# The first and last chunk of a selective scan cut from 1024 to 512 tokens, and the casts of W_in and W_out moved

## The edit

The first and the last chunk hold one section each, the three between them two, so there are 5 chunks and 1280 steps, 512 of them over 512 tokens. Ahead of the loop only `in 0` is left and behind it only `out 7`; `in 1` and `in 2` go beside the first chunk, `out 5` and `out 6` beside the last, the rest beside the middle three. In the short chunks the decay, both products, the scan and the sum work on 512 columns. The fp32 W_in is cast by 16 DMAs straight into SBUF that the scan uses later (the tiles of B and C, the two buffers of operands, the buffers of the state); `in 0` multiplies from there, and the bf16 weights are stored to HBM from there for the other phases. The loop begins only when these stores are done. The cast of W_out is issued at step 256. The quantization of w1 and w2 takes a piece every 7 steps in place of every 5. Cut to its core:

```diff
 SS = 1024
-NSS = L // SS
+LENGTH = [512, 1024, 1024, 1024, 512]
+NCH = len(LENGTH)
+FIRST = [sum(LENGTH[:_c]) // SEC for _c in range(NCH)]
+CHUNK = [_c for _c in range(NCH) for _ in range(LENGTH[_c] // SEC)]
+BCOL = [512, 0, 0, 0, 0]
...
-NU = NSS * G * NS
+NU = NCH * G * NS
...
-PROLOGUE = [("mod", 0), ("in", 0), ("in", 1)]
-CHUNKS = [[("in", 2), ("in", 3), ("mod", 1), ("in", 4)],
-          [("in", 5), ("in", 6), ("rs", 0), ("out", 0)],
-          [("in", 7), ("out", 1), ("out", 2)],
-          [("out", 3), ("out", 4), ("out", 5)]]
-EPILOGUE = [("out", 6), ("out", 7)]
-ORDER = PROLOGUE + [p for c in CHUNKS for p in c] + EPILOGUE
+PROLOGUE = [("mod", 0), ("in", 0)]
+
+STRETCHES = [(GU - 22, [("in", 1), ("in", 2)]), (22, []),
+             (3 * GU, [("in", 3), ("in", 4), ("mod", 1), ("in", 5), ("rs", 0), ("out", 0), ("in", 6),
+                       ("out", 1), ("out", 2), ("in", 7), ("out", 3), ("out", 4)]),
+             (10, []), (GU - 10, [("out", 5), ("out", 6)])]
+EPILOGUE = [("out", 7)]
+ORDER = PROLOGUE + [p for _n, ps in STRETCHES for p in ps] + EPILOGUE
...
-for _c in CHUNKS:
-    _all = [(p, i) for p in _c for i in range(phase_steps(p))]
-    for _u in range(GU):
-        BESIDE.append(_all[len(_all) * _u // GU:len(_all) * (_u + 1) // GU])
+for _n, _ps in STRETCHES:
+    _all = [(p, i) for p in _ps for i in range(phase_steps(p))]
+    for _u in range(_n):
+        BESIDE.append(_all[len(_all) * _u // _n:len(_all) * (_u + 1) // _n])
...
-PIECE_UNITS = 5
+PIECE_UNITS = 7
...
-    r_h = ring("r_h", 3, [128, SS], F32)
+    b_h = sb("b_h", [128, 3 * SS], F32)
+    r_h = [b_h[:, i * SS:(i + 1) * SS] for i in range(3)]
...
+    w_in0 = ([b_B16[:, i * PAIR:(i + 1) * PAIR] for i in range(6)] + [b_C16[:, i * PAIR:(i + 1) * PAIR] for i in range(6)]
+             + [r_g[i][:, 0:PAIR] for i in range(2)] + [b_h[:].bitcast(BF16)[:, i * PAIR:(i + 1) * PAIR] for i in range(2)])
...
-                if s == 0 and j % 4 == 0:
-                    sp.wait_ge(s_win[j // 4], 16)
-                load_w(W0[p] + j, win_bf[:, j * PAIR:(j + 1) * PAIR])
+                if s == 0:
+                    sp.wait_ge(s_win[j], 16)
+                    sp.dma_start(out=win_bf[:, j * PAIR:(j + 1) * PAIR], in_=w_in0[j]).then_inc(s_winst, 16)
+                else:
+                    if s == 1 and j == 0:
+                        sp.wait_ge(s_winst, 16 * G)
+                    load_w(W0[p] + j, win_bf[:, j * PAIR:(j + 1) * PAIR])
...
+        def load_BC(dst, row, c, q, t0, t1, done):
+
+            sp.dma_start(out=dst[:, 2 * q * SS:(2 * q + 2) * SS].rearrange("p (n t) -> p n t", t=SS)
+                         [:, :, BCOL[c] + t0:BCOL[c] + t1],
+                         in_=bc_hbm[c][row:row + 1, 2 * q:2 * q + 2, t0:t1].broadcast_to((128, 2, t1 - t0))
+                         ).then_inc(done[q], 16)
...
-        sp.wait_ge(s_bcst, 64)
+
+        sp.wait_ge(s_winst, 16 * G)
+        sp.wait_ge(s_bcst, 32)
         load_g(0)
...
+            if 160 <= u < 192 and u % 4 == 0:
+                if u == 160:
+                    sp.wait_ge(s_bcst, 64)
+                load_BC(b_B16, 0, 1, (u - 160) // 4, 0, SEC, s_B)
+                load_BC(b_C16, 1, 1, (u - 160) // 4, 0, SEC, s_C)
...
-            act.activation(ps_dA[u % 2][:], r_g[j % 2][:, 0:SS], AF.Exp, scale=c_A[:, g * NS + n:g * NS + n + 1]
+            t = LENGTH[j // G]
+            act.activation(ps_dA[u % 2][:, 0:t], r_g[j % 2][:, 0:t], AF.Exp, scale=c_A[:, g * NS + n:g * NS + n + 1]
                            ).then_inc(s_dA, 1)
...
-            dve.tensor_tensor(r_bt[u % 3][:], r_g[j % 2][:, SS:2 * SS], b_B16[:, n * SS:(n + 1) * SS], OP.mult
+            t = LENGTH[c]
+            o = n * SS + BCOL[c]
+            dve.tensor_tensor(r_bt[u % 3][:, 0:t], r_g[j % 2][:, t:2 * t], b_B16[:, o:o + t], OP.mult
                               ).then_inc(s_bt, 1)
...
-                dve.tensor_tensor_scan(r_h[u % 3][:], ps_dA[u % 2][:], r_bt[u % 3][:], st_h[:, col:col + 1],
+                t = LENGTH[u // GU]
+                dve.tensor_tensor_scan(r_h[u % 3][:, 0:t], ps_dA[u % 2][:, 0:t], r_bt[u % 3][:, 0:t], st_h[:, col:col + 1],
...
-                w = r_w[wl % 3]
+                w = w_in0[j] if s == 0 else r_w[wl % 3]
...
-        for j in range(3):
+        for j in range(8):
             load_mod(j, W0[("mod", 0)] + j)
-        for j in range(4):
-            pool.dma_start(out=win_bf[:, j * 4 * PAIR:(j + 1) * 4 * PAIR], in_=win[:, j * 4 * PAIR:(j + 1) * 4 * PAIR]
-                           ).then_inc(s_win[j], 16)
-            if j == 0:
-                for k in range(3, 8):
-                    load_mod(k, W0[("mod", 0)] + k)
-        pool.dma_start(out=wout_bf, in_=W_out).then_inc(s_wo, 16)
+        for j in range(G):
+            pool.dma_start(out=w_in0[j], in_=win[:, j * PAIR:(j + 1) * PAIR]).then_inc(s_win[j], 16)
...
+            if u == GU:
+                pool.dma_start(out=wout_bf, in_=W_out).then_inc(s_wo, 16)
...
-                pool.tensor_tensor(r_tmp[v % 4][:], r_h[v % 3][:], b_C16[:, n * SS:(n + 1) * SS], OP.mult
+                t = LENGTH[c]
+                o = n * SS + BCOL[c]
+                pool.tensor_tensor(r_tmp[v % 4][:, 0:t], r_h[v % 3][:, 0:t], b_C16[:, o:o + t], OP.mult
                                    ).then_inc(s_tmp, 1)
```

More of the change, by code:

```diff
@@ L72 @@
         EMPTIED += FILLS[_p[0]]
-        _w += LOADS[_p[0]]
+        _w += LOADS[_p[0]] if _p != ("in", 0) else 0
         _l += {"in": 2, "out": 1, "rs": 0}[_p[0]]
@@ L130, in build_program @@
     yg_hbm = scratch("yg_hbm", [NSEC, 128, G, SEC])
-    bc_hbm = scratch("bc_hbm", [NSS * 2, NS, SS])
-    g_hbm = scratch("g_hbm", [NSS, G, 128, 4, SS])
+    bc_hbm = [scratch(f"bc_hbm{c}", [2, NS, LENGTH[c]]) for c in range(NCH)]
+    g_hbm = [scratch(f"g_hbm{c}", [G, 128, 4, LENGTH[c]]) for c in range(NCH)]
     PREP_SRC = {"w1": w1T, "w2": w2T}
@@ L233, in build_program @@
     s_cast = sem("s_cast")
-    s_win = [sem(f"s_win{i}") for i in range(4)]
+    s_win = [sem(f"s_win{i}") for i in range(G)]
+    s_winst = sem("s_winst")
     s_wo = sem("s_wo")
@@ L307, in wait_used @@
     def wait_used(eng, wl):
-        p = [q for q in ORDER if W0[q] <= wl][-1]
+        p = [q for q in ORDER if W0[q] <= wl and q != ("in", 0)][-1]
         j = wl - W0[p]
@@ L362, in inp @@
             p = ("in", s)
-            c, half = divmod(s, 2)
-            t0 = half * SEC
+            c = CHUNK[s]
+            t0 = (s - FIRST[c]) * SEC
             if i == 0:
@@ L380, in inp @@
                 sp.wait_ge(s_evD, EMPTIED_N[F0[p] + PAIRS + 3 * j + 1])
-                sp.dma_start(out=g_hbm[c, j, :, 3, t0:t0 + SEC], in_=r_sr[j % 2]).then_inc(s_srst[j % 2], 16)
+                sp.dma_start(out=g_hbm[c][j, :, 3, t0:t0 + SEC], in_=r_sr[j % 2]).then_inc(s_srst[j % 2], 16)
             if 48 <= i < 86 and (i - 48) % 12 == 0:
@@ L384, in inp @@
                 sp.wait_ge(s_evD, EMPTIED_N[F0[p] + PAIRS + 3 * (4 * j + 3) + 2])
-                sp.dma_start(out=g_hbm[c, 4 * j:4 * j + 4, :, 2, t0:t0 + SEC].rearrange("g p t -> p g t"),
+                sp.dma_start(out=g_hbm[c][4 * j:4 * j + 4, :, 2, t0:t0 + SEC].rearrange("g p t -> p g t"),
                              in_=r1[:, 4 * j * SEC:(4 * j + 4) * SEC].rearrange("p (g t) -> p g t", t=SEC)
@@ L389, in inp @@
                 sp.wait_ge(s_xd, s + 1)
-                sp.dma_start(out=bc_hbm[2 * c, :, t0:t0 + SEC], in_=b_B).then_inc(s_bcst, 16)
-                sp.dma_start(out=bc_hbm[2 * c + 1, :, t0:t0 + SEC], in_=b_C).then_inc(s_bcst, 16)
+                sp.dma_start(out=bc_hbm[c][0, :, t0:t0 + SEC], in_=b_B).then_inc(s_bcst, 16)
+                sp.dma_start(out=bc_hbm[c][1, :, t0:t0 + SEC], in_=b_C).then_inc(s_bcst, 16)
             if 92 <= i < 108 and i % 2 == 0:
@@ L395, in inp @@
                 o = (k % 2) * 2 * SEC
-                sp.dma_start(out=g_hbm[c, 2 * k:2 * k + 2, :, 0, t0:t0 + SEC].rearrange("g p t -> p g t"),
+                sp.dma_start(out=g_hbm[c][2 * k:2 * k + 2, :, 0, t0:t0 + SEC].rearrange("g p t -> p g t"),
                              in_=r3[:, o:o + 2 * SEC].rearrange("p (g t) -> p g t", t=SEC)
@@ L402, in inp @@
                 o = (4 + (k % 2) * 2) * SEC
-                sp.dma_start(out=g_hbm[c, 2 * k:2 * k + 2, :, 1, t0:t0 + SEC].rearrange("g p t -> p g t"),
+                sp.dma_start(out=g_hbm[c][2 * k:2 * k + 2, :, 1, t0:t0 + SEC].rearrange("g p t -> p g t"),
                              in_=r3[:, o:o + 2 * SEC].rearrange("p (g t) -> p g t", t=SEC)
@@ L420, in outp @@
                 for k in range(2):
-                    sp.wait_ge(s_ygst[k], 16 * (G // 2) * (s // 2 + 1))
+                    sp.wait_ge(s_ygst[k], 16 * (G // 2) * (CHUNK[s] + 1))
                 sp.wait_ge(s_t2st, 16 * in_before(p))
@@ L463, in load_B @@
                 sp.wait_ge(s_bt, (c - 1) * GU + (G - 1) * NS + 2 * q + 2)
-            sp.dma_start(out=b_B16[:, q * 2 * SS:(q + 1) * 2 * SS],
```

(63 more changed lines are left out.)

## The computation

```python
h = _layernorm(x) * (1 + ca) + sa
proj = _layernorm(h, ln_gamma, ln_beta) @ W_in + b_in          # 1024 -> 2 * 2048
u, res = split(proj)
u = silu(causal_conv4(u) + conv_b)
dt, Bm, Cm = split(u @ W_x)
delta = softplus(dt @ W_dt + b_dt)
h_t = exp(delta_t * A) * h_(t-1) + (delta_t * u_t) * B_t       # per channel and state
y_t = sum_n h_t[:, n] * C_t[n] + u_t * D
x = x + ga * ((y * silu(res)) @ W_out + b_out + h)
h = _layernorm(x) * (1 + cb) + sb
x = x + gb * (q(relu(q(q(h) @ q(w1) + b1))) @ q(w2) + b2)      # q: 8-bit fixed point
```

## Baseline

| | |
|---|---|
| time, median of 2 runs | 4436.85 us (4435.86 to 4437.83) |
| profiled execution, its own time | 4449.62 us |
| span of its slowest core (core 5) | 4447.5 us |
| VectorE busy | 3530.0 us (79%) |
| TensorE busy | 2868.5 us (64%) |
| ScalarE busy | 2516.2 us (57%) |
| GpSimd busy | 2195.4 us (49%) |
| scan steps, first and last start | 500.5 and 4072.9 us |

### One profiled run, no edit

How to read it: one execution, slowest core, us unless ns; L and a number is a source line. 1 busy time by engine, 2 the same in 40 slices (tenths; PEclk the granted TensorE clock), 3 DMA queues, 4 the chain that set the end, 5 groups by cost and what they waited for, 6 DMA issues and landing times.

```text
span 4447.5 us, 51451 instructions; the slowest of 8 cores (4412.4 to 4447.5 us)
## 1 busy us (share of the span) xinstructions
PE 2868.5 (64%) x11792; PEld 1074.9 (24%) x11792; DVE 3530.0 (79%) x3108; ACT 2516.2 (57%) x3844; POOL 2195.4 (49%) x1062
## 2 busy tenths in 40 slices
PE   1457257475358466474685665876858768687879
PEld 0113012021113022131231221332323223232334
DVE  1012399998999899999999999999999899996211
ACT  3154577868576868656555675646555465453322
POOL 0000155555655556656666665666666666664000
PEclk8678578586567587695797866988979889788989
DMA  9843534444634643234345334352553524434444
GB/s 143 141 135 117 182 126 143 134 154 138 162 127 146 198 137 127 90 121 152 117 142 174 105 96 131 113 185 85 172 164 116 160 89 137 137 109 145 130 159 156
DMA packets 228201, 611.29 MB, mean 137 GB/s; under 512 B 22688, under 2 KB 105088, under 8 KB 217024
## 3 DMA queue, kind: packets, MB, share of 16 engines
q1 hardware_dynamic: 223104, 579.39, 41.3%
q0 software_dynamic: 4800, 28.61, 4.9%
HBM read 510.44 MB, written 140.77 MB: 146 GB/s over the span
## 4 chain that ended last, share of the span: by engine, by line
issue 26%; PE 23%; DVE 21%; ACT 15%; DMA 7%; POOL 2%; SPq 2%; another core or an unknown queue 1%; DVEq 1%; ACTq 0%; POOLq 0%
DVE r_h L1029 11%; PE ps_w L1197 5%; DVE r_bt L995 5%; ACT ps_dA L750 5%; PE ps_w L1211 4%; PE ps_w L1171 3%; PE ps_w L1105 3%; PE ps_w L1111 3%; POOL r_tmp L1293 2%; DMA r_w<-wout_bf 2%; PE ps_y L1239 2%; DMA r_w<-w2q_bf 2%; DMA r_w<-wmod 1%; ACT b_s L658 1%
## 5 line engine op out<-in xcount | busy, mean ns | idle before, releaser
L1293 POOL TENSOR_TENSOR r_tmp<-r_h,b_C 128x1024 bf16<-128x1024 f32 x1024 | 2176.8, 2126 | 1805.9 <-DVE r_bt L995 1793.1
L1029 DVE TENSOR_TENSOR_SCAN r_h<-ps_dA,st_h,r_bt 128x1024 f32<-128x1024 f32 x1024 | 2396.9, 2341 | 33.2 <-ACT st_h L764 32.2
L750 ACT ACTIVATE ps_dA<-r_g,c_A 128x1024 f32<-128x1024 bf16 x1024 | 1141.9, 1115 | 841.9 <-DVE r_h L1029 831.6
L1239 PE MATMUL ps_y<-r_tmp,c_eye 128*128 128x512 bf16 x2048 | 767.7, 466 | 820.7 <-POOL r_tmp L1293 671.1
L995 DVE TENSOR_TENSOR r_bt<-r_g,b_B 128x1024 bf16<-128x1024 bf16 x1024 | 700.0, 684 | 9.9 <-DMA b_B<-bc_hbm 9.7
L1197 PE MATMUL ps_w<-b_t,r_w 128*128 128x512 bf16 x2048 | 486.1, 390 | 33.9 <-ACT b_t L704 33.9
L1211 PE MATMUL ps_w<-b_u,r_w 128*128 128x512 bf16 x2048 | 476.8, 384 | 11.7 <-DMA r_w<-w2q_bf 11.7
L1239 PEld LDWEIGHTS ps_y<-r_tmp,c_eye 128*128 128x128 bf16 x2048 | 169.8, 102 | 1280.3 <-issue 1207.1
L1105 PE MATMUL ps_w<-b_u,r_w 128*128 128x512 bf16 x1024 | 279.7, 423 | 191.6 <-DVE b_s L876 138.4
L876 DVE SCALAR_TENSOR_TENSOR b_s<-b_s,ps_w 128x512 bf16<-128x512 f32 x128 | 86.5, 676 | 239.0 <-ACT b_s L633 176.1
L1197 PEld LDWEIGHTS ps_w<-b_t,r_w 128*128 128x128 bf16 x2048 | 204.1, 100 | 293.1 <-issue 64.4
(11 more groups left out here) (123 smaller groups left out, 2535.7 us busy)
## 6 DMA issues: line engine op xcount, KB each, us to landing
r_w<-win_bf SPq DMA_DIRECT2D x128, 640.0 KB, 4.6
r_w<-w2q_bf SPq DMA_DIRECT2D x144, 512.0 KB, 4.2
r_g<-g_hbm SPq DMA_DIRECT2D x64, 1024.0 KB, 6.8
r_w<-w1q_bf SPq DMA_DIRECT2D x128, 512.0 KB, 3.7
g_hbm<-b_u SPq DMA_DIRECT2D x128, 256.0 KB, 2.4
r_w<-wout_bf SPq DMA_DIRECT2D x64, 512.0 KB, 4.2
b_u<-xs SPq DMA_DIRECT2D x32, 512.0 KB, 8.8
g_hbm<-b_s SPq DMA_DIRECT2D x128, 128.0 KB, 4.2
```

What stands on the lines that cost most here:

```text
L750: act.activation(ps_dA[u % 2][:], r_g[j % 2][:, 0:SS], AF.Exp, scale=c_A[:, g * NS + n:g * NS + n + 1]).then_inc(s_dA, 1)
L1029: dve.tensor_tensor_scan(r_h[u % 3][:], ps_dA[u % 2][:], r_bt[u % 3][:], st_h[:, col:col + 1], op0=OP.mult, op1=OP.add).then_inc(s_scan, 1)
L1239: mm = pe.matmul(ps_y[:, hh * 512:(hh + 1) * 512], c_eye[:], r_tmp[v % 4][:, hh * 512:(hh + 1) * 512], start=(n == 0), stop=False)
L1293: pool.tensor_tensor(r_tmp[v % 4][:], r_h[v % 3][:], b_C16[:, n * SS:(n + 1) * SS], OP.mult).then_inc(s_tmp, 1)
```

## Timing with the edit

Run time went down by 3.6%.

The changed kernel took 4284.9 us (median of 11 runs) against 4438.0 us (10 runs). In some executions the cores of one die run at a lower granted clock and 60 to 200 us longer, whatever the kernel; comparisons here leave them out, which makes it 4262 to 4299 us (mean 4277) against 4435 to 4443 us (mean 4438). The ratio of these is 0.9637, with an interval of 0.9614 to 0.9661, so the change is worth 3.6%.

A forecast was written before the change was run, and what follows sets the result against it. VectorE was taken to bound the scan's stretch, latency the phases around it. Prologue 255 us, loop 3860 (VectorE 3544, idle about 237, crowding 80) and 187 behind it sum to 4302 us, range 4225 to 4385.

The forecast's parts named there:

- The two ends: Ahead of and behind the loop: moving `in 1` takes 190 us off ahead; moving `out 6` leaves 187 us behind.
- The route of W_in, with W_out out of the way ahead of the loop: In `in 0` ahead of the loop: casting W_in straight into SBUF, without read back, returns about 55 us.
- W_out's price in the loop: In the loop, where the cast of W_out is issued: the forecast had no term for it.
- The moved work: In the loop: `in 1` and `out 6` cost VectorE 43 + 31 us there, 74 in its sum.
- The added steps: In the loop: 256 more scan steps, a short one at 1678 ns, add 85 us of VectorE's time.
- Idle time of VectorE in the loop: In the loop: idle time grows from 190 to about 237 us with the steps, plus 80 for crowded short chunks.
- The way to a slower kernel: Short chunks: waits on ScalarE's and TensorE's background work make 502 steps 3.0 us, total about 4750 us; slower 0.04.

## Looking back

### Why the prediction was right, and where a term of it was off

The forecast was 4302 us and a gain of over 2%; measured were 4285 us and 3.6%. The main cause is that the kernel's two ends, in which VectorE is busy a sixth of the time, hold one section each instead of two. With the chunks alone the kernel took 4313 and 4329 us instead of 4437: on core 0 187 us less ahead of the loop, 180 less behind it, 237 more in the loop. The new route of W_in gave 45 us more ahead of the loop. Moving the cast of W_out into the loop gave 37 there and, as one transfer, took 44 back in the loop.

- **The two ends.** Forecast: 190 us off ahead of the loop by moving `in 1`, and 187 left behind it (its own terms, 372 less 190, make 182). Measured: 187 off, and 188 left on core 0. On core 5, the slowest of the profiled execution, 212 were left, with a granted clock of 0.78 in that stretch against 0.89 on core 0: its TensorE was more often at 1.2 in place of 2.4 GHz. Right, with that spread.
- **The route of W_in, with W_out out of the way ahead of the loop.** Forecast: 55 us, from the three stops in `in 0`, 63 us in sum, put down to the cast of W_in. Measured: 82 us with the new chunks and 88 with the old ones. The size was off and so was the place. Of the three stops only the last, 37.7 us, went away, and it belonged to W_out: it ended 2 us behind the landing of that cast, and with the cast of W_out alone put back ahead of the loop a stop of 35.6 us stood there again and the loop began 37 us later. The first two stops stayed (25 us before, 32 in the changed kernel). The other 45 us came with W_in's route and with the loads of the modulation all standing ahead of it. Of these 26 are an earlier start of the multiplications (86.4 against 112.4 us on core 0), for which the forecast had no term. The order of the loads and the way through SBUF changed together, and no run parts them.
- **W_out's price in the loop.** The forecast gave it none; this step failed. The cast of 4096 KB at step 256 took 48.8 us to land, held the next load of x for 49.5 us and stopped the scan for 35 to 42 us on every core. Put back ahead of the loop, it made a store of 128 KB land after 52.9 us in place of 14.6, and the kernel took 4276 us, against a mean of 4277 with the cast in the loop: no gain. In 16 pieces beside the steps it cost nothing that shows: 4231 to 4235 us.
- **The moved work.** Forecast: 74 us of VectorE for `in 1` and `out 6` in the loop. Measured with the chunks alone: 148 us more busy time, less 79 for the added steps, leaves 69. Right.
- **The added steps.** Forecast: 1678 ns for a short step from a fixed part of 165 ns per instruction, +85 us. Measured: 1709 ns by the means; with one chunk of the kernel before cut in two and nothing moved, VectorE was busy 79 us longer for the 256 steps, and the time was 59 to 70 us longer. The size was right, the reasoning only roughly: the fixed parts are larger (205 and 188 ns), and part of them overlaps with the neighbour. The Trainium skill, "VectorE: DVE Perf Modes", section "The TRN2 errata — SBUF-src ops pay a fixed extra latency per instruction", says that operations of VectorE with sources in SBUF pay a fixed cost each and puts its measured size at about 150 cycles, 156 ns at the 0.96 GHz it gives; the trace agrees in kind and has 188 ns for the product here, and 205 ns for the scan, one of whose sources lies in PSUM.
- **Idle time of VectorE in the loop.** Forecast: 316 us, 80 of them for the crowding of both short chunks. Measured on core 0: 294, of which 40 are the W_out gap. The sum was near, its place was not. The first short chunk took 2.4 us per step and left VectorE idle for 107 us of 614; the last took 1.9 us per step and left it idle for 16 of 476. In the first ScalarE is busy 453 of 614 us, in the last 276 of 476, so it had room in both. 57 of the 107 us are VectorE's waits for ScalarE's first pass over the pieces of w1 and w2, and ScalarE in turn waited 51 us for the loads of those pieces. Why just these loads land late was not tried.
- **The way to a slower kernel** (short steps of 3.0 us, bound by ScalarE and TensorE) did not happen: ScalarE has about 26% of the first chunk left.

So the direction and the main terms were right by their reasons, but that the forecast came within 17 us (25 of the mean) was in part luck. The stretch ahead of the loop gave 27 us more than forecast, by causes that the forecast did not name, and the loop's idle time held a gap of about 40 us that nobody foresaw, in place of crowding that the last short chunk did not have.

### What to carry to other kernels

Where a pipelined loop is bound by one engine and its start and end by latency, cutting the first and last chunk in half pays as long as three costs stay below what the ends lose (here 366 us on core 0): the added fixed cost in the loop (here 79 us of VectorE for 256 more steps), the moved work (here 69 us), and the idle time that it brings. A background transfer of megabytes costs time even if nobody waits for it: look for the small loads and stores issued around it, and cut it into pieces of the size of its neighbours. Moving it whole only moved the cost, here from 37 us ahead of the loop to 44 us in it. When a stop ends, look at which transfer landed just then, and not only at the one that the code waits for. When a phase moves, read not only its stops but also when it begins.

### What the runs showed of the hardware

- The 4096 KB cast from HBM to HBM took 48.8 us to land and made a load of x take as long (49.5 against a median of 8.8 us). Beside it ahead of the loop, a store of 128 KB took 52.9 us in place of 14.6. The same bytes in pieces of 256 KB landed in a median of 4.8 us each, the transfers of SyncE beside them within 11.5 us, and they left no wait of the scan for the state over 4.5 us in the middle chunks.
- The scan instruction costs 1273 ns at 512 and 2341 ns at 1024 columns: (2341 - 1273) / 512 = 2.09 ns per column and 205 ns besides. The means of the added scans and products sum to +100 us for 256 more steps, where VectorE's busy time rose by 79: neighbouring instructions overlap.
